# Edge pass of a graph network: ACT's norms and mish in other phases, the last two groups' products reordered, the node pass's first steps moved inside

### What is the reference?

```
h        = relu(layernorm(x))
e        = concat([h[src], h[dst], edge_attr])        # 5000 x (512 + 512 + 64)
messages = mish(mish(e @ W1 + b1) @ W2 + b2)          # 5000 x 512
agg      = segment_sum(messages, dst)
u        = mish(concat([h, agg]) @ W3 + b3)
y        = h + u @ W4 + b4
x        = x + layernorm(y) * gamma + beta
# then three more layers (three GCN steps with batch norm, three GCN steps, one SAGE step)
```

### Which lines change?

- ACT, all groups: the norms 4 to 7 of the next group stand after the copies of the messages (`edge_out`), no longer between the second mish of a round; the first of the four first-stage mish of a group is done one phase earlier, beside the messages; `edge_hi` of either stage stands one step earlier. DVE's clips and lows follow.
- The loop ends after the last W1 round. W3 of group 8 (`edge_w3_last`) now stands before W2 of group 9, in the four `acc` banks, with the input block as the outer loop; W2 of group 9 and W3 of group 9 use four banks (`yps` and `tps`). ACT does the first mish of group 9 beside the messages of group 7.
- `turn_weights` of B0 stands before W3 of group 9. The node pass's loads of x, its first statistics, first norm, first turn and first split are inside the edge pass. Its first tile multiplies by W3 before it adds the gathered messages. The split of W4 stands behind the edge pass, waited for only from the second tile on.

```diff
                 if g == 7:
                     table_sync(sp)
-                if g == EG + 1:
+                if g == EG - 1:
+                    sp.wait_ge(*at("Et", WC * (EG - 1)))
+                    for t in range(5):
+                        node_load(sp, t)
+                if g == EG:
                     sp.wait_ge(*at("Et", WC * EG - 1))
                     sp.dma_start(rows[:, 12:16, :], chunks(a[L0 + "W4"])).then_inc(S("W4wide_wl"), 16)
+                if g == EG + 1:
                     sp.wait_ge(*at("W3awhi", KC))
                     sp.wait_ge(*at("W3awlo", KC))
                     sp.dma_start(w_raw[:, :, :], chunks(a[L1 + "W"][0])).then_inc(S("B0wl"), 16)
                 for j in range(4):
                     k = (g - 2) * 4 + j
                     sp.wait_ge(*at("Emout", k + 1))
-                    sp.dma_start(rows_of(table, k, MSG), msg_out[:, k % 2, :]).then_inc(S(f"Emput{k % 2}"), 16)
+                    sp.dma_start(rows_of(table, k, MSG), msg_row(k)).then_inc(S(f"Emput{k % 2}"), 16)
...
             if j >= 2:
                 pe.wait_ge(*at("Emout", k - 1))
-            elif g + 1 < EG:
+            else:
                 pe.wait_ge(*at("Ev2", 4 * (g + 1) + j + 3))
-            else:
-                pe.wait_ge(*at("Emout", k - 1))
             if j == 0:
                 pe.wait_ge(*at("Elo2", 4 * g + 4))
             y, js = yps[k % 2][:, :], slice(j * P, (j + 1) * P)
...
                 last = pe.matmul(y, e2_hi[:, c, js], wd_hi[:, c, :], start=False, stop=c == KC - 1)
             last.then_inc(S("Ew3mm"), 1)
+        def bank3(g, j):
+            return acc[j] if g == EG - 2 else (yps + tps)[j] if g == EG - 1 else yps[j % 2]
+        def bank2(g, o):
+            return (yps + tps)[o] if g == EG - 1 else yps[o % 2]
+        def msg_row(k):
+            last = k - (ET - 6)
+            return v_buf[:, last, :] if 0 <= last < 4 else msg_out[:, k % 2, :]
+        def edge_w2_last(pe):
+            g = EG - 1
+            pe.wait_ge(*at("Elo1", 4 * g + 4))
+            for o in range(4):
+                if o < 2:
+                    pe.wait_ge(*at("Emout", 4 * (g - 2) + o + 3))
+                elif o == 2:
+                    pe.wait_ge(*at("Nzh_lo", 1))
+                y, os = bank2(g, o)[:, :], slice(o * P, (o + 1) * P)
+                for c in range(KC):
+                    pe.matmul(y, wc_hi[:, c, os], e1_lo[:, c, :], start=c == 0, stop=False)
+                    pe.matmul(y, wc_lo[:, c, os], e1_hi[:, c, :], start=False, stop=False)
+                    last = pe.matmul(y, wc_hi[:, c, os], e1_hi[:, c, :], start=False, stop=c == KC - 1)
+                last.then_inc(S("Ew2mm"), 1)
+        def edge_w3_last(pe, g):
+            for c in range(KC):
+                pe.wait_ge(*at("Elo2", 4 * g + c + 1))
+                for j in range(4):
+                    if c == 0:
+                        if g == EG - 1:
+                            pe.wait_ge(*at("Ev2", 4 * g + j + 1))
+                        else:
+                            pe.wait_ge(*at("Ev1", 4 * (g + 1) + j + 1))
+                    y, js = bank3(g, j)[:, :], slice(j * P, (j + 1) * P)
+                    pe.matmul(y, e2_lo[:, c, js], wd_hi[:, c, :], start=c == 0, stop=False)
+                    pe.matmul(y, e2_hi[:, c, js], wd_lo[:, c, :], start=False, stop=False)
+                    last = pe.matmul(y, e2_hi[:, c, js], wd_hi[:, c, :], start=False, stop=c == KC - 1)
+                    if c == KC - 1:
+                        last.then_inc(S("Ew3mm"), 1)
         def edge_tensor(pe):
             pe.wait_ge(s_consts, 3)
             edge_turn(pe, 0, 0)
             edge_turn(pe, 0, 1)
-            for g in range(EG + 2):
+            for g in range(EG):
                 if g < EG:
                     for c in range(WC):
                         if c + 2 < WC:
...
                         edge_w3(pe, g - 2, j)
                     if j >= 2 and g + 1 < EG:
                         edge_turn(pe, g + 1, j - 2)
+            edge_w3_last(pe, EG - 2)
+            pe.wait_ge(*at("Ezlo", WC * EG))
+            pe.wait_ge(*at("Nh", 1))
+            turn(pe, tps[0], h_row(0)).then_inc(S("Nt1"), 1)
+            edge_w2_last(pe)
+            pe.wait_ge(*at("Emout", 4 * (EG - 1)))
             turn_weights(pe, "B0", w_raw)
+            edge_w3_last(pe, EG - 1)
...
             k = 4 * g + j
             act.wait_ge(*at("Ew3mm", k + 1))
-            if k >= 2:
+            if k >= ET - 2:
+                act.wait_ge(*at_dma("Emput", k - 6, 2))
+            elif k >= ET - 6:
+                act.wait_ge(*at("Elo1", ET))
+            elif k >= 2:
                 act.wait_ge(*at_dma("Emput", k - 2, 2))
-            nc.scalar.activation(msg_out[:, k % 2, :], yps[k % 2][:, :], ACT.Copy).then_inc(S("Emout"), 1)
+            nc.scalar.activation(msg_row(k), bank3(g, j)[:, :], ACT.Copy).then_inc(S("Emout"), 1)
...
             edge_z_scalar(act, 0, 1)
-            for g in range(EG + 2):
+            for g in range(EG):
+                if g == 1:
+                    edge_mish(act, 1, 0, 0, 0)
+                    edge_mish(act, 1, 0, 0, 1)
                 for c in range(WC):
-                    if g < EG and c + 2 < WC:
+                    if c + 2 < WC:
                         edge_z_scalar(act, g, c + 2)
-                    if 1 <= g <= EG:
-                        if c < 8:
-                            edge_mish(act, 1, g - 1, c // 2, c % 2)
-                        if c >= 2 and c % 2 == 0:
-                            edge_hi(act, 1, g - 1, c // 2 - 1)
-                    if g >= 2 and c % 2 == 1:
+                    if g >= 1:
+                        if c < 6:
+                            edge_mish(act, 1, g - 1, 1 + c // 2, c % 2)
+                        if c % 2 == 1:
+                            edge_hi(act, 1, g - 1, c // 2)
+                    if g >= 2 and c % 2 == 0 and c < 8:
                         edge_hi(act, 2, g - 2, c // 2)
                     if g + 1 < EG and c >= 5:
                         edge_norm(act, g + 1, c - 5)
...
                     if g == 0 and c == 8:
                         act.wait_ge(*at("W3bwl", 16))
                         split_hi(act, "W3b", wd_hi, w_raw, 0, KC)
-                if g == EG:
-                    act.wait_ge(*at("Ew1mm", WC * EG))
-                    act.wait_ge(*at("W3awl", 16))
-                    split_hi(act, "W3a", wa_hi, w_raw, 0, KC)
                 for o in range(4):
-                    if 1 <= g <= EG:
+                    if g >= 1:
                         edge_mish(act, 2, g - 1, o, 0)
                         edge_mish(act, 2, g - 1, o, 1)
-                    if g + 1 < EG:
-                        edge_norm(act, g + 1, 4 + o)
+                if g == EG - 1:
+                    break
                 for j in range(4):
                     if g >= 2:
                         edge_out(act, g - 2, j)
-                    if j >= 2 and g + 1 < EG:
+                    edge_norm(act, g + 1, 4 + j)
+                    if g >= 1 and j < 2:
+                        edge_mish(act, 1, g, 0, j)
+                    if j >= 2:
                         edge_z_scalar(act, g + 1, j - 2)
-            act.wait_ge(*at("W4wide_wl", 16))
-            for c in range(KC):
-                nc.scalar.activation(wa_hi[:, KC + c, :], rows[:, 12 + c, :], ACT.Copy).then_inc(S("W4whi"), 1)
+            g = EG - 1
+            for j in range(4):
+                edge_out(act, g - 2, j)
+                if j < 3:
+                    edge_mish(act, 1, g, j, 0)
+                    edge_mish(act, 1, g, j, 1)
+                if j >= 2:
+                    edge_hi(act, 2, g - 1, 2 * j - 4)
+                    edge_hi(act, 2, g - 1, 2 * j - 3)
+            edge_mish(act, 1, g, 3, 0)
+            edge_mish(act, 1, g, 3, 1)
+            for o in range(4):
+                edge_hi(act, 1, g, o)
+            act.wait_ge(*at("Et", WC * EG))
+            node_h(act, 0)
+            act.wait_ge(*at("Ew1mm", WC * EG))
+            act.wait_ge(*at("W3awl", 16))
+            split_hi(act, "W3a", wa_hi, w_raw, 0, KC)
+            for j in range(4):
+                edge_out(act, g - 1, j)
+            node_zh(act, 0)
+            for o in range(4):
+                edge_mish(act, 2, g, o, 0)
+                edge_mish(act, 2, g, o, 1)
+                if o >= 1:
+                    edge_hi(act, 2, g, o - 1)
+            edge_hi(act, 2, g, 3)
             split_turned_hi(act, "B0", wc_hi)
+            for j in range(4):
+                edge_out(act, g, j)
...
-                    if 1 <= g <= EG:
+                    if g >= 1:
                         if c % 2 == 0 and c < 8:
-                            edge_clip(dve, 1, g - 1, c // 2)
+                            edge_u(dve, 1, g - 1, c // 2)
+                            if c < 4:
+                                edge_clip(dve, 1, g - 1, 2 + c // 2)
                         if c % 2 == 1:
```

(90 more changed lines are left out.)

### What did one profiled run look like?

One profiled execution on the slowest core, in us unless ns is written; L12 is line 12 of the kernel. 1 busy time (PEld: TensorE's weight loads), 2 busy tenths in 40 slices (PEclk: granted clock), 3 DMA queues, 4 the chain that ended last, 5 costly groups with the idle time before them and its releaser, 6 DMA issues.

```text
span 3997.2 us, 51640 instructions
## 1 busy us (share of the span) xinstructions
PE 3749.3 (94%) x17105; PEld 2858.9 (72%) x17105; DVE 2749.8 (69%) x5405; ACT 2033.7 (51%) x3278; POOL 1473.4 (37%) x1747
## 2 busy tenths in 40 slices
PE   6899977999999998899989889999999999999999
PEld 4677765777777774587578558877776776777777
DVE  7656544999999987744954687765556665665766
ACT  4666664565656556544844567752222223444332
POOL 3443102666666655201600442222225554443222
PEclk9999988999999999999999989999999999999999
DMA  3233322322232227323312337653335554322222
GB/s 113 72 106 110 103 73 85 93 84 93 83 93 83 93 71 231 130 98 106 85 74 98 101 101 219 220 172 98 96 96 159 163 162 125 99 95 90 99 98 92
DMA packets 253818, 445.87 MB, mean 112 GB/s; under 512 B 63170, under 2 KB 63426, under 8 KB 253554
## 3 DMA queue, kind: packets, MB, share of 16 engines
q1 hardware_dynamic: 195314, 339.36, 25.4%
q0 software_dynamic: 58240, 103.18, 9.7%
HBM read 287.71 MB, written 238.31 MB: 132 GB/s over the span
## 4 chain that ended last, share of the span: by engine, by line
PE 81%; DVE 7%; ACT 4%; issue 4%; DMA 2%; POOL 1%; POOLq 0%; DVEq 0%; ACTq 0%; SPq 0%
PE acc L614 18%; PE acc L616 18%; PE acc L615 18%; PE yps L1369 10%; PE tps L621 7%; PE acc L1311 2%; DVE st_all L1468 1%; DMA rr<-table,slot_src 1%; DVE kept L1377 1%; PE yps L621 1%; PE acc L621 1%; POOL rr L606 1%; ACT rows L752 1%; PE acc L791 1%; PE acc L793 1%
## 5 line engine op out<-in xcount | busy, mean ns | idle before, releaser
L614 PE MATMUL acc<-w_hi,kz_lo 128*128 128x512 f32 x2212 | 903.8, 409 | 29.4 <-DVE kz_lo L1387 27.4
L616 PE MATMUL acc<-w_hi,kz_hi 128*128 128x512 f32 x2212 | 869.0, 393 | 0.0
L615 PE MATMUL acc<-w_lo,kz_hi 128*128 128x512 f32 x2212 | 863.4, 390 | 0.0
L606 POOL DMA_INDIRECT rr<-table,slot_src x395 | 412.4, 1044 | 951.3 <-issue 561.3
L1392 ACT ACTIVATE kz_hi<-tps 128x512 fp32r<-128x512 f32 x395 | 235.9, 598 | 928.9 <-PE tps L621 928.8
L1369 PE MATMUL yps<-rr,sel 128*128 128x512 f32 x1106 | 590.9, 618 | 65.7 <-DMA rr<-table,slot_src 46.1
L1377 DVE SCALAR_TENSOR_TENSOR kept<-yps,dinv,kept 128x512 f32<-128x512 f32 x474 | 355.0, 749 | 404.7 <-PE yps L1369 404.5
L614 PEld LDWEIGHTS acc<-w_hi,kz_lo 128*128 128x128 f32 x2212 | 417.8, 189 | 103.7 <-issue 27.4
L616 PEld LDWEIGHTS acc<-w_hi,kz_hi 128*128 128x128 f32 x2212 | 416.6, 188 | 94.0
L615 PEld LDWEIGHTS acc<-w_lo,kz_hi 128*128 128x128 f32 x2212 | 419.0, 189 | 77.3 <-issue 0.2
L621 PEld LDWEIGHTS tps<-ident,kept 128*128 128x128 f32 x1580 | 197.7, 141 | 211.3 <-issue 137.9
(11 more groups left out here) (240 smaller groups left out, 8108.6 us busy)
## 6 DMA issues: line engine op xcount, KB each, us to landing
table<-tb SPq DMA_DIRECT2D x316, 256.0 KB, 3.4
table<-kept SPq DMA_DIRECT2D x158, 256.0 KB, 2.0
x_d<-y_buf SPq DMA_DIRECT2D x79, 256.0 KB, 3.4
table<-tb_buf SPq DMA_DIRECT2D x79, 256.0 KB, 3.6
kept<-table SPq DMA_DIRECT2D x79, 256.0 KB, 4.4
rr<-x_d SPq DMA_DIRECT2D x79, 256.0 KB, 2.9
x_d<-kept SPq DMA_DIRECT2D x79, 256.0 KB, 3.2
x_in<-x_d SPq DMA_DIRECT2D x79, 256.0 KB, 3.0
```

What stands on the lines that cost most here:

```text
L606: return pool.indirect_dma_start(dest, None, table[:, :], bass.IndirectOffsetOnAxis(ap=col, axis=0), bounds_check=table.shape[0] - 1, oob_ ...
L614: pe.matmul(y, lo[:, cs], wh[:, w_at + c, :], start=open_ and c == 0, stop=False)
L615: pe.matmul(y, hi[:, cs], wl[:, w_at + c, :], start=False, stop=False)
L616: last = pe.matmul(y, hi[:, cs], wh[:, w_at + c, :], start=False, stop=close and c == KC - 1)
```

### What were the times without the change?

| what | value |
| --- | --- |
| time, median of 3 runs (lowest to highest) | 4002.95 us (4002.68 to 4003.44) |
| the profiled execution's own time | 3998.84 us |
| its span in the profile | 3997.2 us |
| PE busy over the span | 3749.3 us (94%) |
| DVE, ACT, POOL busy | 2749.8 us (69%), 2033.7 us (51%), 1473.4 us (37%) |
| PE busy in 200 to 250 us (edge pass, in full swing) | 46.41 of 50 us, granted clock 1.00 |
| PE busy in 550 to 600 us (its end) | 30.17 of 50 us, granted clock 0.82 |
| PE busy in 600 to 650 us (its end, start of the node pass) | 38.40 of 50 us, granted clock 0.88 |
| PE busy in 700 to 750 us (node pass) | 50.00 of 50 us, granted clock 1.00 |

### What happened to the run time?

Faster: a run takes 1.8% less time than it did.

The changed kernel takes 3932.39 us (median of 4 runs, 3931.56 to 3934.89) against 4002.81 us before (4001.02 to 4003.44): 70.4 us less, a ratio of 0.9823 with a 95% interval of 0.9811 to 0.9836. The two profiled executions took 3998.84 and 3932.59 us, 66.3 us apart; the one of before was a quick run of its kernel, so the traces have to explain 66, and the other 4 lie in the spread of the runs.

A forecast was written before the change was run, and what follows sets the result against it. TensorE was taken to set the edge pass's time, waiting for ACT in two places. About 20 us from the loop and 35.6 from the end, together 55, taken as 53, off 4002.95 gave 3950 us, 8 times in 10 between 3937 and 3965.

The forecast's parts named there:

- both waits: In the full rounds, TensorE's waits for the first mish's low part and the message copies, 25.0 us together, should nearly vanish.
- the first term of the sum: In the loop: 25.0 us of waits nearly vanish, less some 5 us of new wait, a gain of about 20 us.
- The end: Last groups and start of node pass: the first node sum comes at 626 instead of 661.6 us, a gain of 35.6 us.
- small waits: Whole kernel: small waits will reappear, so 53 us were taken instead of 55.
- The new wait of 0.6 us in each round: In the loop: the next group's first splits stand behind a norm and half a mish, some 5 us in all.
- The first wait: After W3 of group 7: about 4 us until the high and low parts of group 8 are there.
- W3 of group 8: At the end of the edge pass: takes 12 us, done while ACT finishes the first mish of group 9.
- W2 of group 9: At the end of the edge pass: runs from about 594 to 605 us.
- the last mish: At the end of the edge pass: the last mish and its split end near 612 us.
- the last quarter of W3 of group 9: At the end of the edge pass: only W3's last input block, some 3 us, stands behind the last mish and its split.
- From the clearing of the gather buffer to the first node sum: Start of the node pass: about 7 us instead of 12.8, as the product is done earlier.
- The rival: First splits become the limit, 5 us more in each of nine rounds, about 4012 us; chance of over 0.2% slower 0.02.

### Why was the prediction right in direction and too small?

**What carried the gain.** Moving two pieces of ACT's work took every stall out of TensorE's rounds, and this gave 35.6 of the 66 us that the traces differ by; given to the old kernel alone, the new order of the rounds took 4001.0 to 3965.3 us, 35.7 less. The new end gave the other 30.3; alone it took 4001.0 to 3972.2 us.

**Right: both waits vanish.** The forecast was that the wait of W2 for the low parts of the first mish (12.7 us in the trace before) and that of W3 for the message copies (12.3) go, each by one of the moves. Neither is left after the change, and each came back by itself when its move was undone: 13.3 us of waiting for copies with the norms put back between the second-stage mish, 16.4 us of waiting for lows with all four first-stage mish put back beside the next round's W1.

**Wrong: the worth of the waits.** The step that failed is the first term of the sum, "about 20 us" for the rounds, made of 25.0 us of waits less 5 us of a new one. It measured 35.6, 15.6 more. The end gave 5.3 us less than forecast, and some 2.6 us had been taken off for small waits that did not come, so the traces differ by 66 us instead of 53. The 15.6 us are 5 of a wait that never came, 4.6 that the sum left out and 6 by which the stalls were dearer than their rows:

- The new wait of 0.6 us in each round, for the first splits behind a norm and half a mish, did not appear at all: from 140 to 540 us no wait of TensorE is left. ACT's timeline of the changed kernel (start, duration):

```profile
330.86 0.58 ACT L981 ACTIVATE msg_out<-yps 128x512 f32<-128x512 f32 x1
331.34 0.80 ACT L755 ACTIVATE rows<-rows,ln_nb,ln_rs 128x512 f32<-128x512 f32 x1
332.04 0.62 ACT L939 ACTIVATE e_buf<-e_buf 128x512 f32<-128x512 f32 x1
...
336.88 0.58 ACT L763 ACTIVATE z_hi<-tps 128x512 fp32r<-128x512 f32 x1
```

  The first high part is done at 337.5 us and its low part, on DVE, at 338.2; W1 of the next group, which needs both, starts at 339.0. From group 3 on the low part is ready 0.7 to 1.0 us ahead in every round. The prediction does not say what the 0.6 us were worked out from, but the room is as small as the overlap of ACT's instructions: a copy of 0.58 us lets the next instruction start after 0.48, and a norm of 0.80 after 0.70, and with the durations of the eleven instructions from 330.86 us laid end to end the high part would be done at 338.2, 0.7 us later. The Trainium skill (ScalarE: Activation LUTs, "What ACT_TABLE_LOAD costs") gives the overlap of back-to-back activations as about 93 ns; the 0.10 us of these two agree. Two steps of one mish, the second of which reads what the first wrote, do not overlap here (0.62 us, the next starts after 0.65).
- The sum left out a wait of 1.1 us for DVE to empty a bank of W2, in the round in which DVE builds the slot table, and the 3.5 us by which the first two rounds became shorter. With the mish put back 3.0 of these 3.5 us were gone again, with the norms put back 0.7; why they arise is not shown.
- Some 6 us are left (35.6 less 3.5 less 26.1 of waits). A stall costs more than its row: in one of the kernel before the next matmul starts 2.13 us after the last, 0.23 of it regular, where the row counts 1.74, and the matmul behind it is 0.11 late again. And behind two of its fifteen stalls the granted clock fell to one half (278.3 and 520.7 us, 3.4 us each). At 0.27 us for each stall and 1.5 for each fall this is about 7 us, near what is left; the clock's share of the 15.6 us is thus some 3 us.

How dear the clock can make a stall was then shown directly. With ACT's norms put back in their old place, between the second-stage mish, seven stalls of 1.9 us waiting made the rounds 25.0 us longer: 13.3 of waits, 1.9 for refilling (7 times 0.27), 0.7 up to group 2, and six falls of the clock at about 1.5. Filling those stalls with seven matmuls of no use in each kept the clock at 1.00 and made the kernel 12.7 us faster, 3947.9 instead of 3960.6 us; 9.9 of these lie in the rounds. In the one round in which the clock did not fall behind the unfilled stall, W3 took 13.9 us as with the stall filled, against 15.5 in the others. The Trainium skill (TensorE: Matmul & The Clock Gate, "HAM oscillation — how this bites in real kernels") tells of waits for DMA inside a loop that throttle the clock again in every pass, so that the cost is paid in every pass; here, with waits for ACT, six rounds of seven agree. Why a stall of 1.9 us was followed by a fall in six rounds of seven, stalls near 2.4 us (with the mish put back) in four of seven, and those of the kernel before, most of them 1.6 to 1.9 us, in two cases of fifteen, stays open.

**Nearly right: the end.** Forecast were 48.1 us from the end of W3 of group 7 (577.9) to the first node sum (626); the changed kernel takes 53.4, against 83.7 before, so 30.3 us are gained and not 35.6. The first wait (4 us forecast, 3.4 measured), W3 of group 8 (12, 13.0) and W2 of group 9 (11, 11.5) were as foreseen, and the last mish too. Two steps were not:

- Only the last quarter of W3 of group 9, 3 us, was to stand behind the last mish. The last low is there at 577.2 us, but TensorE comes from the turning of B0 and starts this W3 only at 571.9; it then runs 11.4 us without waiting, until 583.3. At this place TensorE was the limit, not ACT. The forecast's own terms had no room for it: W2 of group 9 was to end at 605 us, and a whole W3 of 12 us behind it does not end by 615:

```profile
570.21 1.91 PE L627 MATMUL acc<-ident,w_raw 128*128 128x128 f32 x16
571.87 0.48 PE L873 MATMUL yps<-wd_hi,e_lo 128*128 128x512 f32 x1
```

- From the clearing of the gather buffer to the first node sum 7 us were forecast and 9.6 measured. The first messages took 4.65 us to land, against 3.34 before; why is not shown. And the product that the forecast dropped from the old 12.8 us had taken 4.6 of them (656.9 to 661.5 us), not 5.8.

Putting the node pass's first steps back behind the edge pass cost 7.7 us, 3940.1 us; so by subtraction the new order of the last two groups, some 22 of the 30.3 us, is the larger part of the end.

**The rival.** That the splits of the next group become the new limit, 5 us in each round, did not come: no round waited for them, though with 0.7 to 1.0 us in hand they were not far from it.

### What carries over to other kernels?

A short stall of TensorE inside a loop can cost more than its row in the list of waits, here up to nearly twice as much: look at the matmuls behind it for the lower clock, and count the stretch until they are fast again. Two causes of stalls should then be judged together, since here either fix alone brought 12 to 14 us and both brought 40. When work is packed tightly on ACT, add up starts and not durations: eleven instructions in a row were done 0.7 us earlier than their durations add up to.

### What did the runs show of the hardware that was not expected?

A stall with about 2 us of waiting, in a stream of matmuls that was otherwise without gaps, was followed by a stretch of 3.4 us at half clock in six rounds of seven, and work without use in the gap prevented it in all seven: in two rounds read side by side, W3's stretch with 62 matmuls took 13.9 to 14.0 us and with 55 matmuls and the stall 15.5 us. Without a stall it took 11.8 us.
